# Attention: the input read from a second copy that is laid out with channels first, instead of being transposed on TensorE

### What does this kernel compute?

```python
def _L0_attn_ref(x, Wq, bq, Wk, bk, Wv, bv, Wo, bo, rel_emb):      # x: 32 x 256 x 128
    q = heads(x @ Wq + bq)                                         # 16 heads of 8
    k = heads(x @ Wk + bk)
    v = heads(x @ Wv + bv)
    scores = jnp.einsum('bhid,bhjd->bhij', q, k) / math.sqrt(dh)
    scores = jnp.clip(scores, -100000.0, 100000.0)
    scores = scores + jnp.einsum('bhid,ijd->bhij', q, rel_pos)
    attn = jax.nn.softmax(scores, axis=-1)
    attn = attn / (attn.sum(axis=-1, keepdims=True) + 1e-08)
    ctx = jnp.einsum('bhij,bhjd->bhid', attn, v)
    return ctx.transpose(0, 2, 1, 3).reshape(b, l, hid) @ Wo + bo

x = L0_attn_x
x = _layernorm(x + _L0_attn_ref(x, ...))      # then experts, scan, feed-forward
```

### What does the change do?

The host lays the input out a second time as `x_turned`, with channels ahead of tokens. The kernel loads each sequence of it straight into one of two buffers of `xT`, each with a semaphore of its own. `turn_x` on TensorE and `turned_x` on ScalarE are gone, and so is `x_st`. A load of sequence b + 2 waits for the values of sequence b, the last reader of the buffer; `project` waits for the load, and for VectorE to have read the last values out of `ps_m`.

```diff
-        x_st = sb("x_st", [P, TPB, D])
-        xT = sb("xT", [P, L])
+        xT = sb("xT", [P, 2, L])
...
+        x_in = [sem(f"x_in{par}") for par in range(2)]
...
                 def load_x(b):
-                    sp.dma_start(x_st[:], x[bass.ds(b * L, L), :].rearrange("(t p) d -> p t d", p=P)).then_inc(x_in, 16)
+                    sp.dma_start(xT[:, b % 2], x_turned[b]).then_inc(x_in[b % 2], 16)
...
                         load_x(0)
-                        sp.wait_ge(xt_ps, 1)
                         load_x(1)
...
                         if real(b + 2):
-                            sp.wait_ge(xt_ps, b + 2)
+                            sp.wait_ge(v_ps, b + 1)
                             load_x(b + 2)
...
-                def turned_x(b):
-                    act.wait_ge(xt_ps, b + 1)
-                    after(act, v_ps, b)
-                    nc.scalar.copy(xT[:], ps_m[:, 0, :]).then_inc(xt_sb, 1)
...
                     if first:
-                        turned_x(0)
                         query(0)
-                        turned_x(1)
...
-                        if u == 7 and real(b + 2):
-                            turned_x(b + 2)
...
-                def turn_x(b):
-                    pe.wait_ge(x_in, 16 * (b + 1))
-                    after(pe, v_sb, b)
-                    for t in range(TPB):
-                        last = nc.tensor.transpose(ps_m[:, 0, t * P:(t + 1) * P], x_st[:, t], ident[:])
-                    last.then_inc(xt_ps, 1)
...
                 def project(b):
-                    pe.wait_ge(xt_sb, b + 1)
-                    nc.tensor.matmul(ps_m[:, 0, :], wq_sb[:], xT[:], start=True, stop=True)
-                    nc.tensor.matmul(ps_m[:, 1, :], wk_sb[:], xT[:], start=True, stop=True).then_inc(qk_ps, 1)
+                    pe.wait_ge(x_in[b % 2], 16 * (b // 2 + 1))
+                    after(pe, v_sb, b)
+                    nc.tensor.matmul(ps_m[:, 0, :], wq_sb[:], xT[:, b % 2], start=True, stop=True)
+                    nc.tensor.matmul(ps_m[:, 1, :], wk_sb[:], xT[:, b % 2], start=True, stop=True).then_inc(qk_ps, 1)
...
-                        turn_x(0)
                         project(0)
                         values(0)
-                        turn_x(1)
                         scores(0, 0, 0)
...
-                        if u == 7 and real(b + 2):
-                            turn_x(b + 2)
...
+        "x_turned": np.asarray(inputs["L0_attn_x"]).reshape(B, L, D).transpose(0, 2, 1),
```

More of the change, by code:

```diff
@@ L255, in relative_row, with attention @@
     return min(max(r, 0), 2 * MAX_SEQ - 2)
-def attention(nc, x, wq, bq, wk, bk, wv, bv, wo, bo, rel_tab, x1_all, routing, arena, w_gate, b_gate, packed_w):
+def attention(nc, x, x_turned, wq, bq, wk, bk, wv, bv, wo, bo, rel_tab, x1_all, routing, arena, w_gate, b_gate, packed_w):
     sem = nc.alloc_semaphore
@@ L311, in attention @@
         q_dram = nc.dram_tensor("q_dram", [2, P, L], FP32).ap()
-        (weights_in, masks, zeroed, x_in, x_all_in, xt_ps, xt_sb, qk_ps, q_sb, k_sb, v_ps, v_sb,
+        (weights_in, masks, zeroed, x_all_in, qk_ps, q_sb, k_sb, v_ps, v_sb,
          q_saved, q_c_in, q_blk_ok, q_rel_ok) = (sem(n) for n in
-            ("weights_in", "masks", "a_zeroed", "x_in", "x_all_in", "xt_ps", "xt_sb", "qk_ps", "q_sb", "k_sb", "v_ps", "v_sb",
+            ("weights_in", "masks", "a_zeroed", "x_all_in", "qk_ps", "q_sb", "k_sb", "v_ps", "v_sb",
              "q_saved", "q_c_in", "q_blk_ok", "q_rel_ok"))
@@ L733, in values @@
                     for t in range(TPB):
-                        last = nc.tensor.matmul(ps_m[:, 0, t * D:(t + 1) * D], xT[:, t * P:(t + 1) * P], wv_sb[:],
+                        last = nc.tensor.matmul(ps_m[:, 0, t * D:(t + 1) * D], xT[:, b % 2, t * P:(t + 1) * P], wv_sb[:],
                                                 start=True, stop=True)
```

### What does the profiler show before the change?

One profiled execution on the slowest core, in us unless ns is written; L12 is line 12 of the kernel. 1 busy time (PEld: TensorE's weight loads), 2 busy tenths in 40 slices (PEclk: granted clock), 3 DMA queues, 4 the chain that ended last, 5 costly groups with the idle time before them and its releaser, 6 DMA issues. The chain is left out here.

```text
span 2427.6 us, 62276 instructions
## 1 busy us (share of the span) xinstructions
PE 2166.0 (89%) x23041; PEld 1475.8 (61%) x23041; DVE 2013.5 (83%) x4692; ACT 1856.4 (76%) x5081; POOL 1504.2 (62%) x1153
## 2 busy tenths in 40 slices
PE   6999999999999999988975899999999999667785
PEld 3666666666666666658964566666666666435554
DVE  4777777777777877766777999999999999989995
ACT  4777877777777777764665699999999999635443
POOL 3344433444333465532367799999999999835553
PEclk9999999999999999999997899999999999878887
DMA  3011001111000011122336688888888888500000
GB/s 94 20 24 24 18 21 24 22 24 24 19 22 18 13 26 27 25 89 75 94 93 153 132 190 189 188 189 192 187 192 186 194 183 194 113 1 18 14 18 22
DMA packets 216943, 203.40 MB, mean 84 GB/s; under 512 B 79649, under 2 KB 145730, under 8 KB 216642
## 3 DMA queue, kind: packets, MB, share of 16 engines
q1 hardware_dynamic: 212546, 191.02, 35.1%
q0 software_dynamic: 4096, 8.40, 1.2%
HBM read 167.38 MB, written 31.98 MB: 82 GB/s over the span
## 5 line engine op out<-in xcount | busy, mean ns | idle before, releaser
L1270 POOL TENSOR_TENSOR hs<-hs,c_rep 128x1024 f32<-128x1024 f32 x256 | 601.7, 2374 | 27.2 <-DVE hs L1484 27.0
L1484 DVE TENSOR_TENSOR_SCAN hs<-decay,ps_bx 128x1024 f32<-128x1024 f32 x256 | 576.0, 2271 | 1.6 <-issue 1.6
L518 ACT ACTIVATE probs<-neg_s,neg_max 128x256 f32<-128x256 f32 x1024 | 512.3, 503 | 67.7 <-DVE neg_max L609 67.4
L609 DVE CUSTOM_DVE_ANT_0 neg_s<-clipped,ps_rel 128x256 f32<-128x256 f32 x1024 | 368.9, 416 | 167.9 <-DVE clipped L598 138.2
L1405 ACT ACTIVATE decay<-rep,a_sb 128x255 f32<-128x255 f32 x1024 | 432.0, 500 | 31.1 <-DVE hs L1484 27.1
L526 ACT COPY probsT<-ps_T 128x512 f32<-128x512 f32 x512 | 294.4, 575 | 163.4 <-PE ps_T L771 163.4
L598 DVE TENSOR_SCALAR clipped<-ps_qk 128x1024 f32<-128x1024 f32 x256 | 312.1, 1219 | 88.6 <-PE ps_qk L747 83.8
L1643 PE MATMUL ps_bx<-ident_s,w_bx 128*128 128x128 f32 x2048 | 278.5, 280 | 100.6 <-DVE hs L1484 40.8
L1643 PEld LDWEIGHTS ps_bx<-ident_s,w_bx 128*128 128x128 f32 x2048 | 235.0, 143 | 148.7 <-DVE hs L1484 63.9
L747 PE MATMUL ps_qk<-kT,arena 64*128 64x256 f32 x2048 | 293.2, 405 | 5.5 <-DVE clipped L598 3.5
L758 PE MATMUL ps_rel<-rel_sb,arena 64*32 64x256 f32 x8192 | 281.7, 383 | 6.0 <-POOL arena L422 6.0
(11 more groups left out here) (263 smaller groups left out, 3856.8 us busy)
## 6 DMA issues: line engine op xcount, KB each, us to landing
rep<-d_dram SPq DMA_DIRECT2D x128, 1024.0 KB, 7.8
q_c<-q_dram SPq DMA_DIRECT2D x512, 8.0 KB
d_dram<-delta SPq DMA_DIRECT2D x64, 128.0 KB, 2.7
rows_by_expert<-cum SPq DMA_DIRECT2D x20, 256.0 KB, 2.3
rows<-rows_by_expert SPq DMA_DIRECT2D x20, 256.0 KB
outputs_by_expert<-y_st SPq DMA_DIRECT2D x20, 256.0 KB
arena<-in_moe_packed_w SPq DMA_DIRECT2D x1, 4624.0 KB, 15.0
x_st<-in_attn_x SPq DMA_DIRECT2D x32, 128.0 KB, 2.1
```

Source lines behind the costliest of these rows:

```text
L518: last = nc.scalar.activation(probs[:, u % 2, n], neg_s[:, u % 2, n], ACT.Exp, scale=-1.0, bias=neg_max[:, u % 2, n:n + 1], accum_out=row_ ...
L609: last = nc.vector.tensor_tensor_reduce(out=neg_s[:, u % 2, n], in0=clipped[:, u % 4, hh, c], in1=ps_rel[:, c, hh], scale=-1.0, scalar=3.0 ...
L1270: nc.gpsimd.tensor_tensor(hs[:, g % HB], hs[:, g % HB], c_rep[:, q % 3].unsqueeze(1).to_broadcast([P, CT, L]), ALU.mult).then_inc(prod_ok, 1)
L1484: nc.vector.tensor_tensor_scan(hs[:, g % HB].rearrange("p j t -> p (j t)"), decay[:, g % 4].rearrange("p j t -> p (j t)"), ps_bx[:, g % 2] ...
```

### How long did it take before?

| | before |
|---|---|
| median of three runs | 2431.27 us |
| the profiled execution, its own time | 2429.41 us |
| its span in the profile | 2427.6 us |
| TensorE (PE), busy share of the span | 89% |
| VectorE (DVE) | 83% |
| ScalarE (ACT) | 76% |
| GpSimd (POOL) | 62% |
| granted TensorE clock, mean of the span | 0.959 |
| load of `x_st`, each of 32 | 128 KB, 2.1 us from issue to landing |

### Did it help?

Run time stayed within half a per cent, down by 0.29%.

The changed kernel takes 2424.78 us (median of nine runs, 2420.5 to 2426.06) against 2431.27 us (2427.14 to 2433.21): 6.49 us less, a ratio of 0.9971 with a 95% interval of 0.9962 to 0.998. The forecast was 2421.7 us, 9.6 us less.

The account below looks back on a forecast made before the run. The prediction took attention to be bound by TensorE. It summed 8.4 us in the dense stream and 1.2 us at the start to 9.6 us saved, passed on unchanged by later layers: 2421.7 us, between 2418 and 2427 us.

Parts of the forecast that it names:

- the dense stream: Attention's gapless TensorE work: each removed transpose pair saves 0.27 us, some 31 of 32 pairs, 8.4 us in all.
- the copy that left ScalarE: One copy per sequence in attention, beside TensorE's work: its removal gives nothing by itself and is not counted.
- The start: First projection: starts at about 9.04 instead of 11.51 us, 2.5 us sooner; table load returns 1.28 us, 1.2 us saved.
- The other side: Units 7 and 0: VectorE-dense loop returns 0.27 us each time, new loads crowd start; about 2435 us, no separate chance given.

### Why was the prediction right in direction and range, and where it missed?

**What the change is worth, and why.** The kernel became 6.49 us faster (2431.27 to 2424.78 us) because TensorE is the limit of attention, busy for 519.97 of 520 us, and the change takes two 128x128 transposes per sequence out of its stream. The distance from sequence to sequence fell from 32.95 to 32.77 us. With only those two transposes put back, and the turned load kept, it was 32.94 us again and the kernel took 2429.75 us. That run shows the cause in the dense stream. It also shows that the copy that left ScalarE gave nothing there, as was predicted.

**The start: right.** The forecast was that the projection begins where the transposes stood, 2.5 us sooner, that the table load of 1.28 us moves behind it, and that 1.2 us stay. It began at 9.07 instead of 11.51 us, the table load stood at 11.21 us behind the projection, and the queries were copied 1.12 us sooner. In seven profiles the third block of scores stood at 32.47 and 32.48 us in the kernel before and at 31.21 to 31.48 us in the five with the turned load, so about 1.1 us stay. Behind that block the executions of one kernel differ by more than this: its distance to the second projection was 3.79 us in one profile of the kernel before and 2.40 in the other.

**The dense stream: mechanism right, size wrong.** The prediction counted 0.27 us for each pair, from the pair's first matmul to the next block, times 31, which is 8.4 us. The count is off by one: two of the 32 pairs stand at the start, and 30 lie in the stream. The larger part is the price. Measured are 0.37 us for the first of the 30 and 0.177 us for each of the other 29, about 5.5 us in all. The step that failed is to read the distance to the next start as the price of the block, when the block behind it gets dearer without it. A block of full-size matmuls that stands directly behind the relative scores, with their 64x32 tiles, begins its first weight load together with its first matmul. The transposes had paid for that, and the output product behind them loaded its weights 0.10 us early. With the pair gone the output product pays: its block grew from 0.54 to 0.65 us. In the first sequence, where no output product follows, the pair's distance to the next start was 0.37 us and all of it was saved. The price could be read before the change. In the kernel before, the `values` product has the shape of the output product and stands behind 64-column tiles; its first weight load starts with its first matmul, and it takes 0.64 us to the next start (611.72 to 612.36 us) where the output product takes 0.54:

```profile
611.13 0.65 PE L794 MATMUL ps_c<-r_msk,head_sel 128*64 128x256 f32 x4
611.72 0.52 PEld L734 LDWEIGHTS ps_m<-wv_sb,xT 128*128 128x128 f32 x4 [0.39 <-issue]
611.72 0.71 PE L734 MATMUL ps_m<-wv_sb,xT 128*128 128x128 f32 x4
612.36 1.13 PE L747 MATMUL ps_qk<-kT,arena 64*128 64x256 f32 x8
```

With the output product moved ahead of the relative scores, behind other full-size transposes, it took 0.54 us again, and the distance from sequence to sequence fell by another 0.19 us, to 32.57 or 32.58; the kernel took 2419.34 us. The Trainium skill's page "TensorE: Matmul & The Clock Gate" (Step-by-step: what each phase is for) says that TensorE pulls weight loads ahead of matmuls under way when the row groups do not conflict or the load goes to the background buffer; the 0.10 us of lead behind the transposes agrees with it. Which property of the 64x32 tiles prevents the lead was not tried.

**One loss that was not foreseen.** The prediction took the stream for gapless and its clock for constant. In sequence 24 TensorE idles 2.2 us in both kernels, because two small VectorE operations there are held up beside a GpSimd product and delay the clip that the next scores need. In the changed kernel the granted clock behind that is 0.50, the lower of its two levels (1.2 GHz), until about 829.6 us, and the scores and transposes there take 1.6 us more. In the kernel before it stays at 1.00 after the same idle time. A second profile of each gave the same. With the two VectorE operations moved away from the GpSimd product the idle time was gone, the clock stayed at 1.00, three sequences took 98.76 us instead of 102.58, and the kernel took 2420.32 us. So this place takes back 1.6 us of the gain in the profiles; whether the clock falls there in every execution is not known. The Trainium skill's page "TensorE: Matmul & The Clock Gate" (What's actually happening) says that the clock is throttled by default and that activity releases it; a fall after idle time agrees. Why the idle time brings it down in one kernel and not in the other (2.18 and 2.15 us in the first profiles, 2.16 us in both of the second) stays open.

**The sum.** In the first pair of profiles the changed kernel is ahead by 1.10 us at the third block of scores, by 0.30 us more because its execution reached the second projection sooner from there (3.49 against 3.79 us), which is chance, by 0.37 us for the first pair in the stream and by 29 x 0.177 = 5.1 us for the others, and it loses 1.6 us in sequence 24: 5.3 us. The last `values` product moved by 5.31 us and the last block of matmuls by 5.03 us. In the second pair of profiles the last `values` product moved by 3.89 us only, since there the stretch ahead of the second projection was 1.15 us shorter in the kernel before. The layers behind attention add spread of their own: what follows the last `values` product took 1384.9 to 1388.9 us over seven profiles. The median of the runs moved by 6.49 us (interval about 4.9 to 9.2 us), which holds this sum but not the 9.6 us of the forecast. One kernel's runs spread over 5.6 us, so the measured time alone could not have told 5 us from 6.49; the distances within the profiles can.

**Why the time still fell inside the range.** The terms that the profiles bear out are 1.1 us at the start, 5.5 us in the stream and -1.6 us in sequence 24, or 5.0 us, which would give 2426.3 us. That is just under the upper end of the range, 2427 us. So the width of the range covered a stream term 2.9 us too high and a loss that was not counted, and that both fitted in was partly luck. The 1.5 us from these 5.0 us to the measured 6.49 lie within the spread of the runs and are not explained further.

**The other side did not occur.** The fear was that VectorE, dense in units 7 and 0, returns the gain. There the next block followed without a wait, and TensorE is busy for 519.96 of 520 us after the change too. Taking a further 0.19 us per sequence out of TensorE's stream, by moving the output product, still shortened every sequence by that much.

### What carries over to other kernels?

Where an engine works without gaps, removing a block is worth its distance to the next start less what the block behind it then costs more. To see that before the change, look in the same trace for a block of the neighbour's shape that already stands behind the kind of block that the neighbour will follow. Order TensorE's blocks so that full-size matmuls stand together, since here a change from full-size matmuls to small tiles cost about 0.1 us and the change back about as much. A short idle time in a busy stream deserves a look at the granted clock behind it, and a tiny VectorE operation that takes microseconds at what GpSimd does beside it.

### What was not expected of the hardware?

- Two VectorE operations of 8 elements per partition took 1.72 and 2.47 us beside a GpSimd product, and each ended with one half of it; moved away, the first took 0.16 us. By the Trainium skill's page "SBUF — State Buffer" (SBUF: two separate sides), a VectorE operation with two inputs from SBUF and a GpSimd operation that reads SBUF share a pair of ports under an exclusive lock; these durations agree. VectorE's clip, which reads PSUM, took its usual 1.21 us beside the same product once the two operations were moved.
- The granted clock fell to 0.50 for over 3 us after 2.16 to 2.18 us of idle time in three profiles, and stayed at 1.00 after 2.15 to 2.17 us in three others, so the length of the idle time alone does not decide it.
- Near the start, a block of eight score matmuls took 2.08 us at 32.47 us in one profile of the kernel before and 1.13 us at 32.48 us in the other, though the row of the granted clock says 1.00 in both. Such a block took 2.08 us at a granted clock of 0.50 in sequence 24 of the changed kernel and 1.13 us at 1.00, so the clock was probably at its lower level there and the row misses it. The stretch from this block to the second projection, 3.79 us in the one and 2.40 us in the other, makes the whole of the 1.38 us by which their second `values` products differ.
